# Attention weights transposed in one piece and spread by ScalarE, and softmax denominators formed with tokens on partitions

**Profile.** One profiled execution on the slowest core, in us unless ns is written; L12 is line 12 of the kernel. 1 busy time (PEld: TensorE's weight loads), 2 busy tenths in 40 slices (PEclk: granted clock), 3 DMA queues, 4 the chain that ended last, 5 costly groups with the idle time before them and its releaser, 6 DMA issues.

```text
span 1489.8 us, 39579 instructions
## 1 busy us (share of the span) xinstructions
PE 1238.2 (83%) x14456; PEld 1130.5 (76%) x14457; DVE 949.7 (64%) x2408; ACT 424.4 (28%) x725; POOL 584.3 (39%) x694
## 2 busy tenths in 40 slices
PE   5988898798789789779979453999999999999930
PEld 4876886687677678668868353999999999999930
DVE  5888889778788698698797744333333333333336
ACT  2443332323323323323423112222222222222200
POOL 3441545444453452543444204013414414415735
PEclk9999998899899989889889766999999999999965
DMA  5210030030120110210200322121221211213328
GB/s 185 91 48 2 2 112 12 2 121 1 52 72 2 62 62 2 80 43 2 80 30 3 106 99 75 36 94 35 100 71 58 100 65 63 98 38 102 117 87 255
DMA packets 70213, 99.23 MB, mean 67 GB/s; under 512 B 6544, under 2 KB 62496, under 8 KB 68816
## 3 DMA queue, kind: packets, MB, share of 16 engines
q1 hardware_dynamic: 51472, 58.25, 12.3%
q0 software_dynamic: 8256, 29.76, 5.9%
q10 hardware_dynamic: 10368, 9.44, 1.8%
HBM read 60.55 MB, written 36.88 MB: 65 GB/s over the span
## 4 chain that ended last, share of the span: by engine, by line
PE 59%; DVE 28%; issue 6%; POOL 4%; ACT 1%; DMA 1%; POOLq 0%; DVEq 0%; ACTq 0%; SPq 0%
PE pM L1109 11%; PE pA L1096 9%; PE pS L1096 9%; PE pY L960 5%; PE pA L876 5%; DVE AT L1229 5%; PE pA L893 4%; PE pM L996 4%; PE pY L1120 3%; DVE AT L1232 2%; DVE big L1256 2%; DVE den L1254 2%; DVE sm L1212 2%; PE pS L898 2%; PE pM L986 2%
## 5 line engine op out<-in xcount | busy, mean ns | idle before, releaser
L876 PE MATMUL pA<-hT_h,big 128*128 128x512 f32 x512 | 177.3, 418 | 20.1 <-issue 16.0
L1564 DVE TENSOR_TENSOR YT<-pS,YT 128x704 f32<-128x704 f32 x72 | 64.2, 892 | 200.6 <-ACT YT L818 200.6
L674 ACT ACTIVATE work<-pA 128x512 f32<-128x512 f32 x224 | 130.1, 592 | 202.0 <-PE pA L876 178.5
L1109 PE MATMUL pM<-big,hT_h 128*128 x864 | 160.4, 286 | 6.1 <-issue 4.1
L1096 PE MATMUL pA<-big,hC_h 128*128 x576 | 147.4, 338 | 1.1 <-DVE hC_l L1551 1.1
L1109 PEld LDWEIGHTS pM<-big,hT_h 128*128 128x128 f32 x864 | 134.9, 189 | 12.2 <-issue 10.1
L1096 PE MATMUL pS<-big,hC_h 128*128 x576 | 139.4, 324 | 0.0
L876 PEld LDWEIGHTS pA<-hT_h,big 128*128 128x128 f32 x512 | 101.1, 198 | 46.8 <-issue 20.0
L1229 DVE STREAM_TRANSPOSE AT<-sm 32x256 f32<-32x256 f32 x256 | 111.2, 434 | 26.5 <-PE pY L960 20.2
L1109 PE MATMUL pM<-big,hT_l 128*128 x432 | 121.4, 281 | 0.0
L694 ACT ACTIVATE sm<-sm 128x128 f32<-128x128 f32 (+1 forms) x128 | 45.4, 362 | 259.8 <-DVE sm L1212 259.6
(11 more groups left out here) (213 smaller groups left out, 3010.1 us busy)
## 6 DMA issues: line engine op xcount, KB each, us to landing
expert_rows<-zrow SPq DMA_DIRECT2D x8, 1152.0 KB
YT<-dispatched_rows SPq DMA_DIRECT2D x72, 128.0 KB, 2.1
expert_rows<-YT ACTq DMA_DIRECT2D x72, 128.0 KB, 1.7
work<-w POOLq DMA_DIRECT2D x6, 1408.0 KB, 7.2
x_sb<-x SPq DMA_DIRECT2D x8, 512.0 KB, 6.9
xr<-x SPq DMA_DIRECT2D x8, 512.0 KB, 4.6
rows<-mod_rows SPq DMA_DIRECT2D x8, 512.0 KB, 5.3
x_after_attention<-x SPq DMA_DIRECT2D x8, 512.0 KB, 3.3
```

Source lines behind the costliest of these rows:

```text
L674: nc.scalar.activation(dst, src, ACT.Copy).then_inc(s_pe, 1)
L876: last = mm(pA[:, (KD + 7 * g + i) % 2, :], still, moving, start=(k == 0 and m == 0), stop=(k == KD - 1 and m == 2))
L1109: last = mm(pXY[:, 1, 0:D], still, moving, start=(c == 0 and m == 0), stop=(c == FC - 1 and m == 2))
L1564: v.tensor_tensor(hh[:, :, :], p13[1][:, :, 0:FF // 2], gg[:, :, :], ALU.mult).then_inc(s_mu, 1)
```

**Timings so far.**

| | before |
|---|---|
| time, median of 3 (us) | 1487.15 |
| span of the profiled execution (us) | 1489.8 |
| TensorE matmul busy (us, share) | 1238.2, 83% |
| VectorE busy | 949.7, 64% |
| ScalarE busy | 424.4, 28% |
| GpSimd busy | 584.3, 39% |
| chain of waits, share of TensorE, VectorE, issue | 59%, 28%, 6% |

**Reference program.**

```python
for lvl, (ql, kl, vl) in enumerate(qkvs):          # levels 0 to 4, 2**lvl tokens pooled
    if lvl == 0:                                   # block against itself, causal
        S = einsum('bnid,bnjd->bnij', ql, kl); A = exp(S - S.max(-1))
        y = einsum('bnij,bnjd->bnid', A, vl);  Av = A.sum(-1)
    else:                                          # odd block against the even block before it
        S = einsum('bnid,bnjd->bnij', q2, k1b); A = exp(S - S.max(-1))
        y = einsum('bnij,bnjd->bnid', A, v1b);  Av = A.sum(-1)
        # zero for even blocks; both repeated 2**lvl times along the tokens
    keep = seq_key <= idx                          # only the last token of each 2**lvl
    Ysum += where(keep, y, 0); Asum += where(keep, Av, 0)
out = (Ysum / (Asum + EPS)[..., None]) @ w_out.T + b_out
```

**Modification.** Level-0 weights: VectorE transposes all 128 partitions at once into a compact buffer smT (two instructions a step, one for each e, in place of eight), and ScalarE copies the four groups of 32 partitions into the diagonal blocks of AT, eight copies a step. AT has two buffers, by g % 2; the pooled weights have their own buffer AC, not doubled. Denominators: the sums of the pooled units are taken to their tokens by two matmuls with constant 0/1 matrices (C_S4, C_S5), the addition and the reciprocal are made with tokens on partitions (64 numbers in each), and the reciprocals, written twice 32 columns apart, are transposed by four transposes; the high part and the low part then stand on partitions 0 to 15 and 32 to 47 of one operand, so that one matmul in place of two broadcasts a pair of heads. The broadcasts and divisions are split in parts that stand at several places of the group g = 1. Buffers were moved to make room (ones, rs_done, rsm and dtok lie in wout_sb), and the scratch of the dynamic DMAs is set to 8192.

```diff
+            def spread(b, g):
+                step = b * GROUPS + g
+                if some(2 * step - 2):
+                    act.wait_ge(s_y, 2 * step - 2)
...
+                for e in range(2):
+                    act.wait_ge(s_tr, 2 * step + e + 1)
+                    for quad in range(4):
+                        q = slice(quad * 32, (quad + 1) * 32)
+                        nc.scalar.activation(AT[q, g % 2, e, :, q], smT[q, e, :].rearrange("p (n r) -> p n r", r=32),
+                                             ACT.Copy).then_inc(s_sp, 1)
...
                         if g == GROUPS - 1 and following(b):
                             evac_x(b + 1)
+                        spread(b, g)
...
             def products(b, g):
-                pe.wait_ge(s_at, 24 * step + 24)
+                pe.wait_ge(s_sp, 8 * step + 8)
+                pe.wait_ge(s_at, 16 * step + 16)
...
+            def pooled_sums(b):
+                pe.wait_ge(s_rsd, b + 1)
...
+                to = pM[:, 1, 0:TT * HEADS]
+                mm(to, cst[:, C_S4:C_S4 + P], rsm[:, 0, :, :].rearrange("p t h -> p (t h)"), start=True, stop=False)
+                mm(to, cst[:, C_S5:C_S5 + P], rsm[:, 1, :, :].rearrange("p t h -> p (t h)"),
+                   start=False, stop=True).then_inc(s_dg, 1)
 
             def sums_transposed(b):
-                pe.wait_ge(s_rsd, b + 1)
+                pe.wait_ge(s_dt, b + 1)
...
-                for u in range(UNITS):
-                    last = nc.tensor.transpose(pM[0:HEADS, u // 4, (u % 4) * P:(u % 4 + 1) * P],
-                                               rs_done[:, u, :], ident)
+                for t in range(TT):
+                    last = nc.tensor.transpose(pM[:, 0, t * P:(t + 1) * P], dtok[:, t, :], ident)
...
-            def broadcast_sums(b):
-                pe.wait_ge(s_rd, b + 1)
+            def broadcast_sums(b, chunks):
                 pe.wait_ge(s_dl, b + 1)
...
-                    mm(pM[:, c % 2, :], sel_p[:, c, :], den_h, start=True, stop=False)
-                    mm(pM[:, c % 2, :], sel_p[:, c, :], den_l, start=False, stop=True).then_inc(s_bc, 1)
+                    mm(pM[:, c % 2, :], sel_p[:, c, :], den_hl, start=True, stop=True).then_inc(s_bc, 1)
...
+                    if g == 0 and tail(b):
+                        pooled_sums(b - 1)
...
                     if head(b):
                         heads_v(b, g, (0,))
                         scores(b, g)
-                        heads_v(b, g, (1, 2))
+                    if g == 1 and tail(b):
+                        broadcast_sums(b - 1, (0, 1))
+                    if head(b):
+                        heads_v(b, g, (1,))
+                    if g == 1 and tail(b):
+                        broadcast_sums(b - 1, (2, 3))
+                    if head(b):
+                        heads_v(b, g, (2,))
...
                         if g == 1:
-                            broadcast_sums(b - 1)
+                            broadcast_sums(b - 1, (4, 5, 6, 7))
...
+                    if level == 0:
+                        if some(8 * step):
+                            dve.wait_ge(s_sp, 8 * step - 4 + 4 * e)
+                        v.transpose(smT[:, e, :], sm[:, e, PIECES[0]]).then_inc(s_tr, 1)
+                        continue
                     if some(2 * step):
                         dve.wait_ge(s_y, 2 * step)
                     for quad in range(4):
...
-                        if level == 0:
-                            v.transpose(AT[q, e, 0:2 * TT, quad * 32:(quad + 1) * 32],
-                                        flat[:, 0:2 * TT, :]).then_inc(s_at, 1)
-                            continue
-                        v.transpose(AT[q, e, 2 * TT:, quad * 32:(quad + 1) * 32],
+                        v.transpose(AC[q, e, :, quad * 32:(quad + 1) * 32],
...
+            def keep_sums(b):
+                dve.wait_ge(s_rs, 16 * b + 16)
+                v.tensor_copy(rs_done[:, :, :], rs[:, 0:TT, :]).then_inc(s_da, 1)
+                unit_of = cst[:, C_UNIT:C_END].rearrange("p (u t) -> p u t", u=2)
+                for u in range(2):
+                    last = v.tensor_tensor(rsm[:, u, :, :], rs[:, TT + u:TT + u + 1, :].broadcast_to([P, TT, HEADS]),
+                                           unit_of[:, u, :].unsqueeze(2).broadcast_to([P, TT, HEADS]), ALU.mult)
+                last.then_inc(s_rsd, 1)
+
+            def add_sums(b):
...
+                v.scalar_tensor_tensor(rs_done[:, :, :], pM[:, 1, 0:TT * HEADS].rearrange("p (t h) -> p t h", t=TT),
+                                       SUM_EPS, rs_done[:, :, :], ALU.add, ALU.add).then_inc(s_da, 1)
...
+                v.reciprocal(dtok[:, :, 0:HEADS], rs_done[:, :, :]).then_inc(s_dr, 1)
...
+                v.tensor_copy(dtok[:, :, 32:32 + HEADS], dtok[:, :, 0:HEADS]).then_inc(s_dt, 1)
+
             def sums(b):
                 dve.wait_ge(s_rt, b + 1)
-                v.tensor_scalar(den[:, :], pM[0:HEADS, 0, :], SUM_EPS, None, ALU.add).then_inc(s_dn, 1)
...
-                v.reciprocal(den[:, :], den[:, :]).then_inc(s_rd, 1)
...
-                v.tensor_copy(den_h[0:HEADS, :], den[:, :]).then_inc(s_dh, 1)
+                v.tensor_copy(den_hl[0:32 + HEADS, :], pM[0:32 + HEADS, 0, :]).then_inc(s_dh, 1)
                 dve.wait_ge(s_dh, b + 1)
-                v.tensor_tensor(den_l[0:HEADS, :], den[:, :], f32(den_h)[0:HEADS, :], ALU.subtract).then_inc(s_dl, 1)
...
+                v.tensor_tensor(den_hl[32:32 + HEADS, :], pM[32:32 + HEADS, 0, :], f32(den_hl)[32:32 + HEADS, :],
+                                ALU.subtract).then_inc(s_dl, 1)
...
                     if g == 1 and tail(b):
-                        divide(b - 1)
+                        divide(b - 1, (0, 1, 2, 3))
...
                     if head(b):
                         weights(b, g, 0)
                     if g == 1 and tail(b):
+                        divide(b - 1, (4, 5, 6, 7))
                         low_results(b - 1, 0)
...
-    nc = bacc.Bacc("TRN2", target_bir_lowering=False, num_devices=1)
+    nc = bacc.Bacc("TRN2", target_bir_lowering=False, num_devices=1, dynamic_dma_scratch_size=8192)
```

More of the change, by code:

```diff
@@ L56 @@
 C_TILE = C_CAP + 8
-C_END = C_TILE + TILES
+C_S4 = C_TILE + TILES
+C_S5 = C_S4 + P
+C_UNIT = C_S5 + P
+C_END = C_UNIT + 2 * (UNITS - 2)
 W13, W2 = KD * FF2, FC * D
@@ L116, in build @@
         sel_p = sb("sel_p", [P, 8, P], F32R)
-        ones = sb("ones", [P, P])
         halfneg = sb("halfneg", [P, TT])
@@ L131, in build @@
         bias_row = wout_sb[:, 0:1, :]
-        den_h, den_l = (big[:, 2 * WQ + i * SEQ:2 * WQ + (i + 1) * SEQ] for i in range(2))
+        ones = wout_sb[:, 6, 0:P]
+        dtok = wout_sb[:, 4:6, :].rearrange("p a n -> p (a n)").rearrange("p (t h) -> p t h", t=TT)
+        rs_done = wout_sb[:, 7, 0:TT * HEADS].rearrange("p (t h) -> p t h", t=TT)
+        rsm = wout_sb[:, 6, P:2 * P].rearrange("p (u t h) -> p u t h", u=2, t=TT)
+        den_hl = big[:, 2 * WQ:2 * WQ + SEQ]
         wout_h, wout_l = (big[:, 2 * WQ + 2 * SEQ + i * 8 * D:2 * WQ + 2 * SEQ + (i + 1) * 8 * D]
@@ L158, in build @@
         rs = sb("rs", [P, UNITS, HEADS])
-        rs_done = sb("rs_done", [P, UNITS, HEADS])
-        AT = sb("AT", [P, 2, 5 * 2, P])
+        AT = sb("AT", [P, 2, 2, 2 * TT, P])
+        AC = sb("AC", [P, 2, 2, P])
         MG = sb("MG", [P, 2, 2, P + 64])
+        smT = sb("smT", [P, 2, 2 * TT * 32])
         YT = sb("YT", [P, 8, SEQ])
         YN_h, YN_l = (sb("YN_" + n, [P, 8, SEQ // 2], F32R) for n in "hl")
-        den = sb("den", [HEADS, SEQ])
         rows = sb("rows", [P, 4, D])
@@ L233, in build @@
                  + [wout_sb[:, i * TT:(i + 1) * TT, :].rearrange("p t n -> p (t n)") for i in range(2)]
-                 + [AT[:, :, :, :].rearrange("p a b n -> p (a b n)")[:, i * TT * D:(i + 1) * TT * D] for i in range(2)]]
+                 + [AT[:, :, :, :, :].rearrange("p s a b n -> p (s a b n)")[:, i * TT * D:(i + 1) * TT * D] for i in range(2)]]
         y_high = [work[:, 4 * TT * D:5 * TT * D].rearrange("p (t n) -> p t n", n=D), x_sb[:, :, :]] + [
@@ L275, in build @@
         s_at = sem("s_at")
+        s_tr, s_sp = sem("s_tr"), sem("s_sp")
         s_y = sem("s_y")
@@ L279, in build @@
         s_dh, s_dl, s_yh, s_yl = (sem("s_" + n) for n in ("dh", "dl", "yh", "yl"))
-        s_rt, s_dn, s_rd, s_bc, s_yn = (sem("s_" + n) for n in ("rt", "dn", "rd", "bc", "yn"))
+        s_rt, s_dg, s_da, s_dr, s_dt, s_bc, s_yn = (sem("s_" + n) for n in ("rt", "dg", "da", "dr", "dt", "bc", "yn"))
         s_rows, s_xres, s_xrb = sem("s_rows"), sem("s_xres"), sem("s_xrb")
@@ L412, in body @@
                     if isinstance(b, int) and b == 1:
-                        sp.wait_ge(s_wol, 3)
+                        sp.wait_ge(s_wol, 2)
                     if some(b - 1):
@@ L694, in exps @@
                 nc.scalar.activation(sm[:, e, piece], sm[:, e, piece], ACT.Exp).then_inc(s_ex[level], 1)
+            def spread(b, g):
+                step = b * GROUPS + g
```

(71 more changed lines are left out.)

13 lines of the change are left out of this document (5 added, 8 removed).

**Estimate beforehand.** The prediction took TensorE and VectorE handing work back and forth to bound the attention. Denominators' 60 us and transposes' 20 to 25 us were summed as 1487 less 80, near 1407 us, range 1372 to 1440.

**Effect.** Slower: a run takes 4.6% more time than it did.

The changed kernel takes 1558.88 us (median of 4 runs, 1553.41 to 1560.75) against 1488.71 us for the kernel before in the same comparison: ratio 1.0463, 95% interval 1.0433 to 1.0493. It is slower by about 70 us (the two profiled executions, of 1489.8 and 1551.7 us, are 61.9 us apart). The experts' part takes the same time in both (144 row tiles in about 500 us); all of the loss lies in the attention, where a batch takes about 116 us in place of 107.

What follows compares the result with a forecast made beforehand.

Steps and rivals of the forecast that it cites:

- The sum: Whole kernel: 1487 us less 80, near 1407 us, range 1372 to 1440; faster 0.90, within 0.3% 0.03, slower 0.07.
- What bounds the attention: Attention, up to about 880 us: TensorE and VectorE handing work back and forth set the time; 131 us idle winnable.
- The work of the denominators: Denominators, each batch: some 11 us of VectorE become about 3; eight 512-column matmuls, 4.6 us of TensorE, fall away.
- The step that failed: Denominators, each batch: about 1 us of added small matmuls and a partly returning wait; gain 8 us, 60 in all.
- TensorE waits 5.0 us a batch for the old chain: Denominators: TensorE's wait for the old reciprocal and cast, 5.0 us a batch, counted towards the 8 us gain.
- The transposes: Each of 32 steps: eight of 0.435 us become two, saving 84 us of VectorE; ScalarE gets eight 0.4 us copies.
- little of this is on TensorE's path: Transposes: of the 84 us saved on VectorE, only 20 to 25 us counted as gain.
- The rival: ScalarE's in-order spread delays its evacuations; TensorE waits 3 us more in each of 32 steps, about 1510 us; slower 0.07.

**Why the prediction was wrong.**

The main cause of the measured outcome is the place of the pooled sums in TensorE's order. The new denominators need a matmul over the sums of the batch before, and it stands in group 0 right behind the q and k products, when VectorE hasn't finished those sums. TensorE stopped there for 54.5 us in eight batches, and began its next work at a granted clock of 0.50. Adding only such a wait to the kernel before, with no work changed, took it from 1490.4 to 1554.6 us (one run); moving the pooled sums behind the scores took the change from 1558.9 to 1519.3 us, 40 of the 70 us. Two further costs lay under this one. Moving ScalarE's spread (its eight copies of the weights, one block in its order) to a later place took off another 10 us. Moving VectorE's loop behind 50 more instructions, which ended its stops at the turns of the loop (4.2 to 4.5 us before, 0.03 us after), took off 25 us more. With all three moved the kernel took 1484.0 us, 0.4% below the kernel before (interval 0.25% to 0.6%). The moved buffers and the smaller DMA scratch are still in that kernel, so neither is needed to explain the loss.

The place of the pooled sums is not the only cause that would do. With the old denominators put back and only the transposes and the spread changed, the kernel took 1559.7 us, as much as the whole change; with the new denominators only it took 1538.3 us. The halves cost 69 and 48 us alone and 70 us together.

- **The sum, 1407 us in 1372 to 1440, faster with 0.90.** Measured 1558.88 us. The direction was wrong and not only the size.
- **What bounds the attention.** The prediction said that TensorE and VectorE hand work back and forth and that TensorE's 131 us of idle time in 780 can be won. That holds, and it should have been a warning: in such a stage a new hand-over can cost as much as the work saved. The idle time became 155.5 us.
- **The work of the denominators.** VectorE's 11 us were to become about 3; the new operations take 0.20, 0.35 (two multiplications), 0.23, 0.55, 0.20, 0.68 and 0.68 us, 2.9 together. The broadcasts' matmuls fell from 77.1 us to 32.5 us over the kernel (5.6 us a batch, where 4.6 was counted). The durations of the operations were right; the saving in TensorE's matmuls was counted 1 us too small.
- **The step that failed: about 1 us a batch of added small matmuls "and a wait that comes back in part", so 8 us a batch gained.** The prediction added the lengths of operations and never followed the new one, the pooled sums, to its place in TensorE's order. That place gave a wait of 6.8 us a batch and, in the batch shown, about 2.9 us more behind it at a granted clock of 0.50 (3.53 us in place of 1.84, 2.76 in place of 1.52). With the new denominators alone this made 48 us of loss in place of 60 of gain.
- **"TensorE waits 5.0 us a batch for the old chain", counted as gone.** The 5.0 us are one batch's. Over the kernel the waits put down to the old chain were 21.3 us, and 14.4 us more had no releaser in the profile. With the waits for divisions TensorE was idle ahead of the broadcasts (the matmuls that spread the reciprocals over the partitions) for 44.3 us in the kernel before and is for 46.8 us in the changed one. One reason can be read in the trace: most of the 4.6 us of the old cast was no cost of the cast. It ran while GpSimd did its 2.37 us addition and its pooling; in the two batches where GpSimd did neither beside it the same cast took 0.415 us. In the change VectorE does a subtraction of the maximum beside this addition in six batches, and that is now stretched.

The subtraction in the changed kernel (group by shape, 100 to 960 us: busy us, mean ns), and one stretched case with GpSimd beside it:

```profile
L1251 DVE TENSOR_TENSOR sm<-sm,mx 128x256 f32<-128x256 f32 x56 | 48.8, 871 | 1.9
```

```profile
479.04 4.25 DVE L1251 TENSOR_TENSOR sm<-sm,mx 128x256 f32<-128x256 f32 x1
```

```profile
478.57 2.38 POOL L556 TENSOR_TENSOR xr<-xr,rows 128x1024 f32<-128x1024 f32 x1
480.89 1.05 POOL L505 TENSOR_TENSOR qP<-work 128x512 f32<-128x512 f32 x1
481.89 1.04 POOL L505 TENSOR_TENSOR kP<-work 128x512 f32<-128x512 f32 x1
```

The mean was 469 ns before. Six casts of 4.6 to 5.0 us were stretched by 25 us together, and now six subtractions of 4.2 to 5.3 us are by 24 us. In this reading the stall changed its victim. All six stretched casts and all six stretched subtractions lie beside GpSimd's addition and pooling. In four of its six cases, the one shown among them, the subtraction starts 0.4 to 0.5 us behind GpSimd's addition and takes 4.25 us in place of 0.42; in the other two it starts 0.04 and 0.66 us ahead of the addition and takes 4.67 and 5.30 us. What holds VectorE there isn't shown. No run here took GpSimd's work away, so the reading stays the author's.

- **The transposes.** VectorE's saving was sized right: 256 instructions of 435 ns became 64 of 433 ns, 84 us less. ScalarE's copies were put at 0.4 us and take 413 ns, 105.7 us in all. Wrong was "little of this is on TensorE's path", with 20 to 25 us gained: with the transposes and the spread alone the kernel took 1559.7 us. ScalarE's mean load of 31% hid that its 3.5 us block stands ahead of evacuations that TensorE needs.
- **The rival.** The prediction named this mechanism, ScalarE's in-order block ahead of its evacuations, as its strongest way to a slower end, at 1510 us and a chance of 0.07. Its own terms don't give that time: 3 us in each of 32 steps with no gains on top is 1583 us, and 1510 needs the gains counted too. With the transposes and the spread alone the kernel lost 69 us, TensorE waited 44.5 us for q and k evacuations (no such wait stands in the kernel before), and the shift of VectorE's code gave back 12 us; the other 57 us are put down to the block by these waits, as no kernel with only the transposes and a late spread was run. In the full change these waits are only 6.0 us. The mechanism was seen, its chance was far too small, and the early wait was not seen.
- **Not thought of at all: stops at the turns of VectorE's loop.** With the change VectorE stopped at each of the four turns of its loop, for 1.8 to 2.0 us, where it went on after 0.03 us before. Moving the loop by 50 instructions ended these stops. It took the kernel with pooled sums and spread at their later places from 1509.2 to 1484.0 us, yet the change itself only from 1558.9 to 1556.8, within the uncertainty.

The three costs don't add. Taken away in this order (place of the pooled sums, spread, stops at the turns) they are 40, 10 and 25 us; measured by themselves on the kernel before, the wait is 64 us and the transposes with the spread and the stops 69. Why no more than 6 us of the planned 80 are left in the kernel with all three moved is settled only in part: its waits before the broadcasts (47.7 us), for ScalarE's v evacuations (22.1 us) and at the pooled sums (15.1 us) remain, and no run removes them.

**What to carry to other kernels.**

Where two in-order engines feed each other, price a new operation by its place: list what each engine has to have finished when the other arrives there, before any saving is added up. A block of a few microseconds on an engine that is 31% busy can still delay what stands behind it in that engine's order: here ScalarE's 3.5 us spread, with 44.5 us of TensorE's waits for q and k evacuations in the kernel with the transposes only. A duration that is ten times that of the same operation elsewhere (here a cast of 4.6 us and of 0.415 us) can be a wait in disguise, and then removing the operation may only hand it to the next one.

**What the hardware showed that was not expected.**

VectorE stopped for 1.8 to 4.6 us at each turn of a loop of 299 to 306 instructions in five kernels, and went on after 0.03 us in those with 319 and 326 instructions. A shift of the shorter loops by 50 instructions took the stop away, and the packets of q14 with it (in the whole execution 40 to 21 where the kernel went from 1509.2 to 1484.0 us; from 290 to 740 us 20 to none). In the trace of the change a packet starts between 447.1 and 447.2 us, at the loop's turn, and VectorE goes on at 449.0. That VectorE waits for code there is the author's reading; why a loop stops at one place and not at another is not shown.

TensorE's granted clock was 0.50 in the first 1.5 to 2.4 us behind each of the eight stops at the pooled sums, which were 5.7 to 8.9 us long, and in the batch shown the 16 router matmuls took 3.53 us in place of 1.84 and the v products behind them 2.76 in place of 1.52. By these numbers the stop of 7 us cost nearly 10.
